# Other order of VectorE's work in the last stage of a four-layer graph network

**Profiler page.** The page is one execution under the profiler, slowest core; times in us unless marked ns, Lnnn a source line. Parts: engine busy times, 40 slices in busy tenths (PEclk is TensorE's granted clock), DMA queues, the critical chain, the costliest instruction groups (busy, mean ns, idle before and its releaser), DMA issues.

```text
span 20132.6 us, 333517 instructions
## 1 busy us (share of the span) xinstructions
PE 16274.3 (81%) x71472; PEld 12768.1 (63%) x71472; DVE 9042.8 (45%) x31626; ACT 8673.3 (43%) x22672; POOL 15020.8 (75%) x15668
## 2 busy tenths in 40 slices
PE   8989999888888887666666668888888888888886
PEld 6666666688888887555555545555555555555554
DVE  8999999822222223666666652222222222222223
ACT  5666666533333333222222225444454455444443
POOL 7777777777777777777777767777777777777775
PEclk6555555655555555555555555555555555555555
DMA  2222211111111111222222223223333223222334
GB/s 50 43 43 43 43 30 28 28 17 17 17 17 17 17 17 23 41 41 41 40 41 41 41 58 79 77 77 78 77 77 78 77 77 78 76 77 78 77 77 125
DMA packets 1765265, 1045.18 MB, mean 52 GB/s; under 512 B 1139366, under 2 KB 1544101, under 8 KB 1764933
## 3 DMA queue, kind: packets, MB, share of 16 engines
q0 software_dynamic: 521056, 418.64, 11.9%
q1 hardware_dynamic: 1213020, 589.38, 11.6%
q10 hardware_dynamic: 31142, 36.64, 0.5%
HBM read 940.58 MB, written 102.47 MB: 52 GB/s over the span
## 4 chain that ended last, share of the span: by engine, by line
POOL 27%; issue 24%; DMA 17%; DVE 13%; PE 11%; DVEq 5%; ACT 1%; POOLq 1%; ACTq 0%; SPq 0%
DMA xs<-rows,idx 11%; POOL arena L603 10%; POOL flows L620 9%; POOL xs L585 8%; DMA flows<-arena,back_idx 5%; PE ps L912 4%; PE ps L730 2%; PE ps L858 2%; DVE arena L1594 2%; DVE arena L1720 2%; DVE arena L1592 2%; DVEq L1527 2%; DVE arena L1584 2%; DVE arena L1582 1%; PE ps L866 1%
## 5 line engine op out<-in xcount | busy, mean ns | idle before, releaser
L585 POOL DMA_INDIRECT xs<-rows,idx x6250 | 5951.9, 952 | 1940.9 <-issue 1802.1
L620 POOL DMA_INDIRECT flows<-arena,back_idx x3125 | 3029.0, 969 | 957.0 <-issue 893.1
L603 POOL DMA_INDIRECT arena<-flows,idx x3125 | 2996.6, 959 | 988.6 <-issue 949.6
L585 POOL DMA_INDIRECT xs<-in_x,idx x3125 | 2969.8, 950 | 969.7 <-issue 948.8
L1533 DVE TENSOR_TENSOR S<-ps,S 32x64 f32 (+1 forms) x1875 | 401.9, 214 | 6966.3 <-PE ps L1050 4530.5
L866 PEld LDWEIGHTS ps<-onehot,arena 128*128 128x128 f32 (+1 forms) x12500 | 2693.3, 327 | 0.2 <-issue 0.2
L866 PE MATMUL ps<-onehot,arena 128*128 128x64 f32 (+1 forms) x12500 | 2646.0, 409 | 0.0
L730 PE MATMUL ps<-w,arena 65*128 65x256 f32 x6250 | 2413.0, 570 | 158.8 <-ACT arena L1177 140.4
L730 PEld LDWEIGHTS ps<-w,arena 65*128 65x128 f32 x6250 | 1792.9, 293 | 627.9 <-issue 174.9
L912 PE MATMUL ps<-ident,xs 128*64 128x128 f32 x6250 | 1406.8, 407 | 680.1 <-DMA xs<-rows,idx 678.9
L1199 ACT ACTIVATE arena<-iota,rel 128x64 f32<-128x64 f32 x6250 | 1627.9, 335 | 220.1 <-issue 219.3
(11 more groups left out here) (198 smaller groups left out, 25278.1 us busy)
## 6 DMA issues: line engine op xcount, KB each, us to landing
dst_row<-in_dst_tp SPq DMA_DIRECT2D x1250, 160.0 KB
arena<-in_src_tp SPq DMA_DIRECT2D x625, 320.0 KB
xs<-rows,idx POOLq DMA_INDIRECT x6250
arena<-in_featT SPq DMA_DIRECT2D x625, 80.0 KB
xs<-in_x,idx POOLq DMA_INDIRECT x3125
arena<-flows,idx POOLq DMA_INDIRECT x3125
flows<-arena,back_idx POOLq DMA_INDIRECT x3125, 2.1
idx<-in_src SPq DMA_DIRECT2D x2500, 2.5 KB
```

The lines of the kernel that those rows point to most:

```text
L585: pool.indirect_dma_start(xs[:, slot, t * w:(t + 1) * w], None, rows[layer][:, :], bass.IndirectOffsetOnAxis(ap=idx[:, slot, t:t + 1], axi ...
L603: pool.indirect_dma_start(xs3[:, slot, at:at + hi - lo], None, flows[slot // 2][:, :], bass.IndirectOffsetOnAxis(ap=idx[:, slot, t:t + 1], ...
L620: pool.indirect_dma_start(flows[slot // 2][:, :], bass.IndirectOffsetOnAxis(ap=back_idx[:, slot, t:t + 1], axis=0), held(slot)[:, t, :], N ...
```

**Starting point.**

- time, median of 3 runs: 20090.44 us (20086.88 to 20093.82)
- profiled execution, own time: 20135.03 us
- its span: 20132.6 us
- busy PE / DVE / ACT / POOL: 16274.3 / 9042.8 / 8673.3 / 15020.8 us
- first part sum of the final stage starts: 19973.50 us
- last product (`xn`) of the final stage starts: 20124.39 us
- DVE busy, 20025.6 to 20049.8 us (one piece): 16.00 of 24.20 us
- granted TensorE clock in that stretch: 0.57

**Computes.**

```python
    fwd_agg = jax.ops.segment_sum(flow_fwd, future, num_segments=x.shape[0])
    ...
    bwd_agg = jax.ops.segment_sum(flow_bwd, past, num_segments=x.shape[0])
    flow_total = jnp.concatenate([fwd_agg, bwd_agg], axis=1)
    return _mlp(flow_total, W1n, b1n, W2n, b2n)
...
x = _layernorm(x + _L3_gnn_ref(x, edge_index, edge_attr_16, ...), axis=-1)
```

**Modification.**

`back_totals` sums a slice of a piece's parts. Part 0 of piece k+1 is summed ahead of the copy of piece k (`flow`), parts 1 and 2 behind it, then piece k-1 is finished, then part 3 is summed. The sums of piece 0 stay ahead of the loop.

```diff
-            def back_totals(k):
-                for h, part_ in enumerate(PARTS):
-                    if part_[0] == k:
-                        back_total(h, *part_)
+            def back_totals(k, some):
+                own = [h for h, part_ in enumerate(PARTS) if part_[0] == k]
+                for h in own[some]:
+                    back_total(h, *PARTS[h])
...
-            back_totals(0)
+            back_totals(0, slice(0, None))
             for k, (lo, size) in enumerate(LAST):
-                if k + 1 < len(LAST):
-                    back_totals(k + 1)
+                back_totals(k + 1, slice(0, 1))
                 flow(k, lo, size)
+                back_totals(k + 1, slice(1, 3))
                 if k >= 1:
                     finish(k - 1, *LAST[k - 1])
+                back_totals(k + 1, slice(3, None))
             finish(len(LAST) - 1, *LAST[-1])
```

**Predicted.** VectorE was taken to set the final stage's pace, with one large idle stretch of 5.8 us a round. Net 9.4 + 17.5 - 3.3 = 23.6 us saved, 0.12%, gave 20067 us, range 20055 to 20084.

**Effect.** Change in run time: -0.12%.

| | before | after |
|---|---|---|
| time, median of 20 runs each | 20092.67 us | 20066.13 us |
| ratio, with its 95% interval | | 0.9988 (0.9982 to 0.9993) |
| final stage: first part sum to the end of the last `xn` | 151.18 us | 128.25 us |
| from the first part sum to the first `yc` | 52.12 us | 43.43 us |
| the next three rounds, `yc` to `yc` | 24.14, 24.14, 24.22 us | 18.49, 18.85, 18.56 us |

A forecast was written before the change was run, and what follows sets the result against it.

The forecast's parts named there:

- First normalisation 9.4 us earlier: Start of the final stage: first normalisation behind eleven part sums instead of twelve and without its wait, 3.5 + 5.8 = 9.4 us.
- Three rounds of 18.3 us, a gain of 17.5 us: Next three rounds of the final stage: the 5.8 us idle stretch vanishes from each 24.1 us round, 17.5 us gained.
- TensorE's centring done about 1 us before the two sums: TensorE's chain in a round: it still fits, its centring ending about 1 us before VectorE's two moved part sums.
- 3.3 us given back between the fourth and fifth: Fifth normalisation: about 16.9 us after the fourth instead of 13.6, a part sum now between, no other sums filling the wait.
- The tail as before: End of the final stage, behind the fifth normalisation: no change in its length.
- Up to 1 us of waiting for loads in a round: Loads in the tighter rounds: about 16 us of the 18.3 us, close, so up to 1 us of waiting allowed, an estimate.
- The strongest way to the other side: Three buffers refill too late: four rounds each wait one 6.3 us landing, 25 us, time about 20092 us; chance of slower 0.03.

**Why the prediction was right.**

The prediction forecast 20067 us; 20066.13 us was measured, and the stage became 22.9 us shorter where 23.6 us had been forecast. The main cause of the 0.12% gain: VectorE used to stand still for 5.82 us behind its copy of the transposed sums, waiting for TensorE's first map and centring, and now does two part sums there, 7.1 us of work that it has to do anyway. (A part sum adds up the messages of 512 nodes, a quarter of a piece; a round is the time from one normalisation, its `yc`, to the next.) In the changed trace the wait is gone before four of the seven normalisations, 23.3 us in all. Two runs show that it is the filling that pays. With the copy moved forward and nothing behind it, rounds stayed at 24.15 us (one 24.58, with a stall), and the time was 20090.18 us where the kernel before took 20094.98 us in the same series. Three of the five long waits were still 5.82 us; the other two were 3.96 and 3.64 us, because TensorE had its higher clock there, and the stage was 147.30 us. With one part sum behind the copy the wait was 2.16 us, a round 20.6 us, and the stage 136.98 us, between the 151.18 us of before and the 128.25 us of after.

Why there was a wait at all: VectorE's queue is worked off in order, and the copy that the first map needs stood behind four part sums. With that copy given to ScalarE in the old order, the waits before the first four normalisations vanished without any reordering, and the stage was 121.12 us in the trace. (The time does not show that this stage is shorter than the changed kernel's: 20067.46 us is 27.5 us under the kernel before of its series, and the changed kernel's gain was 26.5 us.) The Trainium skill says the same of the queues (PSUM — Partial Sum Buffer, Engine vs sequencer instructions): those of ScalarE, VectorE and GpSimd are strictly first in, first out. The trace agrees. In the kernel before, ScalarE copied its three quarters of the transposed sums of a piece at 20028.06 (ScalarE's timeline):

```profile
20028.06 1.79 ACT L1433 ACTIVATE S<-ps 32x512 f32<-32x512 f32 x3
```

VectorE copied the fourth quarter of the same piece at 20043.25, right behind its four part sums, 15 us later, and TensorE's first map started at 20044.04.

Step by step:

- *First normalisation 9.4 us earlier.* It came 8.7 us earlier (43.43 us after the first part sum, before 52.12). Two short waits for loads, 0.28 and 0.35 us, took the rest, nearly; with the loads cut to a little over half (32 of 352 columns of the second table) it came at 42.13 us.
- *Three rounds of 18.3 us, a gain of 17.5 us.* They were 18.49, 18.85 and 18.56 us, 16.6 us gained. The shortest was 0.2 us longer than reckoned. Most of that is a break: a part sum takes 3.66 us up to the next instruction where other work follows (19994.84 to the copy at 19998.50) and 3.53 us where another part sum does (19991.31 to 19994.84), and the new order has one such break more in a round. One round had a stall of 0.43 us inside a part sum on top.
- *TensorE's centring done about 1 us before the two sums.* It was done 1.4 us before them, in the round with the stall 1.8 us.
- *3.3 us given back between the fourth and fifth.* It was 3.5 us (17.14 against 13.62). What moved in between is one part sum, 3.54 us, so the term was 0.2 us short of its own reasoning. Nothing is left to fill that wait, and it was 5.82 us again.
- *The tail as before.* It was 1.2 us shorter: fifth to sixth 5.92 us, before 7.09. This term was missed, and it is not the change's: the kernel with the loads cut has the same order and took 7.12 us there. TensorE had its higher clock there in one run and not in the other; the section on the hardware has the rows.
- *Up to 1 us of waiting for loads in a round.* There was none in the three rounds. The DMA share was 1.00, which looked like a limit, but with the loads cut and the rate down from about 340 to 203 GB/s the rounds were 18.48, 18.83 and 18.55 us.

The sum: 8.7 + 16.6 - 3.5 + 1.2 = 23.0 us, the 22.9 us measured but for rounding. The strongest way to the other side, buffers that refill too late and cost 25 us, did not come about: VectorE waited for no load in these rounds, and with the loads cut they were no shorter. The rest of the measured difference, 26.5 against 22.9 us, lies inside the interval of 14 to 36 us. That the forecast of 20067 us was met within 1 us is in part luck: the terms missed by 0.7, 0.9, 0.2 and 1.2 us, not all to one side, and the median of the kernel before, from which the forecast counted, was 20090.44 us then and 20092.67 us now.

The fourth quarter's place behind the finish has no part in the gain. With three part sums between the copy and the finish the stage was 128.70 us and the time 20071.35 us.

**What to carry to other kernels.**

Look on each engine for an instruction that another engine's chain waits for, and for work ahead of it in the same queue that nobody waits for: issue the awaited one first, and put just as much independent work behind it as the other engine's chain is long. More brings nothing: here 3.5 us of the 5.8 us brought 14.2 us, 7.1 us brought 22.9 us, and 10.6 us brought 22.5 us. The same copy on an engine that is idle then, ScalarE, did it without reordering. The stage was 7.1 us shorter still in the trace, some of it through TensorE's clock, but the time gained, 27.5 us against 26.5 us, does not show it. Copying early and putting nothing behind it brought none of this. And first multiply by the number of rounds: a quarter off each of three rounds, with what the start of the stage gave, is 0.12% of a kernel whose final stage is 151 of 20,090 us.

**What the runs showed of the hardware.**

A DMA share of 1.00 in a stretch is not yet a limit on the kernel: at 332 to 344 GB/s and a share of 0.99 to 1.02 the rounds were as long as at 203 GB/s and 0.78. At the start of the stage, where the part sums ran back to back, it was one, though a small one: in the changed kernel they followed each other every 3.58 to 3.64 us at 398 GB/s and a share of 1.07 (19930.8 to 19945.0 us), and with the loads cut every 3.53 to 3.54 us at 244 GB/s and 0.83. The Trainium skill puts the ceiling of the SBUF ports that the 16 engines share at 435 GB/s (DMA: Bandwidth & Descriptors, Where 436 GB/s comes from). None of the stretches named here reached it, and the tight rounds stayed well below the 398 GB/s of the start.

TensorE's granted clock differed between runs of the same order at the same place. The changed kernel, with 0.78 in the stretch table for 20042.45 to 20048.40 us, ran the last piece's first map and the sixth centring so:

```profile
20046.44 0.65 PE L1097 MATMUL ps<-S,w1n 64*64 64x128 f32 x8 [1.92 <-ACT S L1433]
20047.19 1.16 PE L1115 MATMUL ps<-center,yT 128*128 128x128 f32 x8
```

The same order with the loads cut, with 0.50 for the same part of the stage (20074.12 to 20081.24 us):

```profile
20078.09 1.12 PE L1098 MATMUL ps<-S,w1n 64*64 64x128 f32 x8 [1.93 <-ACT S L1434]
20079.13 2.07 PE L1116 MATMUL ps<-center,yT 128*128 128x128 f32 x8
```

In both TensorE had worked without a gap for the 7.7 us before that wait of 1.9 us. Yet the 2.4 GHz level came in time for the changed kernel's tail and not for the other's; in the kernel before the two steps took 1.09 and 2.08 us. A full first map took 3.68 us at the 1.2 GHz level (granted clock 0.50) and 1.94 us where the higher one came, which moves a `yc` that waits for it and for the centring by about 2 us. Differences of that size in a stage of this kind should not be put down to an edit without a look at the matmul rows.
